# Two cross-attention layers on eight cores, with the 42 dummy products at TensorE's beginning taken out

## The chip, the cores and the metric

The kernel runs on the 8 cores of one Trainium2 chip in one launch. Each core takes 4 of the 32 batch entries, and the cores exchange nothing. The time is that of the slowest core, in microseconds (us) on the device. In the profile a die is cores 0 to 3 or cores 4 to 7.

## The reference

Two layers follow each other on 32 sequences of 64 tokens with 256 features. The first attends from `x` to the concatenation of `ctx` and `x` with 16 heads of 16 features and a mask, adds the residual, normalizes, and applies a gelu MLP of 1024. The second reads the result as 64 channels by 256 positions, normalizes it, and attends to `ctx` with 8 heads of 64.

```python
h = jnp.concatenate([x, latents], axis=1)
q = (latents @ q_w + q_b); kv = (h @ kv_w + kv_b)
attn = jax.nn.softmax(jnp.where(full_mask, q @ k.T / DH, -jnp.inf))
attn_out = (attn @ v) @ out_w + out_b + residual
out = gelu(rmsnorm(attn_out, postnorm_w) @ mlp_w1 + mlp_b1) @ mlp_w2 + mlp_b2 + residual
...
q = Wq @ xn + bq; k, v = Wkv @ context + bkv
att = softmax(einsum('nhqc,nhkc->nhqk', q * scale, k * scale))
out = input + Wo @ einsum('nhqk,nhkc->nhqc', att, v) + bo
```

(The reference, condensed: the sums over heads and the reshapes are left out.)

## The kernel before

The work is written as steps, and a table `ORDER` gives for each engine the order of its steps by hand. An engine goes through its steps one after the other. Each step waits on counting semaphores until the steps and loads that it needs are done. A table `BANKS` says which of the eight PSUM banks each product goes to.

The names at the beginning are these. SyncE's queue (SP) issues all loads in the order `h0 h1 sm wq msk wv ctx l1w w2 w1 xq wo2`. `h0` and `h1` are the two halves (by feature) of the transposed tokens with the weights of K, and land in the tiles `hk0` and `hk1`. `sm` is a tile of small vectors (`small`), `wq` the weights of the queries, `wv` those of the values with an identity for transposes (`wvi`).

TensorE's (PE's) steps begin `K.1.0 K.0.0 K.0.1 Q.0 Q.1 K.1.1 s.0.0 s.0.1 V.0 WS s.1.0 s.1.1 t0.0.1`. `K.m.kt` is one product of 512 columns for half `m` of the keys from feature half `kt`. `Q.m` is two products of 256 columns. `s` are the first layer's scores (a mask product of one row, then products of 32 rows), `V` its values, `WS` a product of weights for the second layer, and `t0` transposes of the probabilities. `K.1.0` and `K.0.0` need `h0` alone, `K.0.1` needs `h1`, and `Q.0` needs `wq` too. All matrix operands here are 32-bit floats, and one such product shows as two records in the trace.

VectorE (DVE) begins with `qbs8`, `qs` (small scalings) and `mk` (the mask), then `Ke.0` and `Qe.1`, which bring K and Q out of PSUM. ScalarE (ACT) begins with `Qe.0` and `Ke.1`.

Ahead of all this stands a preamble. VectorE writes zeros to a small tile `warm` (line 612), and TensorE waits for it. Then TensorE multiplies a 128 by 128 block of these zeros with itself `WARM` = 42 times, into the first 128 columns of bank 7. Nothing reads the results. Bank 7's first use by a real step is `s.0.3`, the fourth bank of `s.0.0`, and that product overwrites them.

Of the kernel before, what the change touches and what calls it, by code (L numbers as in the profile page):

```python
# [7 lines left out]
BF16 = mybir.dt.bfloat16  # L8
# [17 lines left out]
    SM[_name] = (SMW, _count)  # L26
    SMW += _count
SM_FIRST = SM["ob"][0]
WARM = 42

ORDER = {
# [59 lines left out]
def unit(i):  # L93

    p, hp, ab = i // NH, i % NH // 2, i % 2
    return 2 * p + ab, hp
# [128 lines left out]
def build(nc, h0_d, h1_d, sm_d, msk_d, wq_d, wv_d, ctx_d, l1w_d, xq_d, wo2_d, w1_d, w2_d, out_d):  # L225
    with ExitStack() as es:
        def sb(name, shape, dt=F32):
            return es.enter_context(nc.sbuf_tensor(name, shape, dt))

        def sem(name):  # L230
            return es.enter_context(nc.semaphore(name))

        bank = [es.enter_context(nc.psum_tensor(f"bank{i}", [128, 512], F32)) for i in range(8)]
# [19 lines left out]
        xq, yy = sb("xq", [128, 1024]), sb("yy", [128, 2, 256])  # L253
        xnat = xq[:, 0:512].rearrange("p (u s) -> p u s", u=2)
        mrow = sb("mrow", [128, NB, 64], BF16)
        onesb, warm = sb("onesb", [128, 128], BF16), sb("warm", [128, 2], BF16)
        qs, qbs = sb("qs", [128, 2]), sb("qbs", [128, 2, 2])
        kT, vv = sb("kT", [128, 2, NB, 128]), sb("vv", [128, NB, 256])
        QD = sb("QD", [128, 2, NB, 2, 64])
# [41 lines left out]

        loads = {n: sem(f"d_{n}") for n in LOADS}
        d_out = sem("d_out")
        pool_init, dve_own, warm_init, pool_own = (sem(n) for n in ("pool_init", "dve_own", "warm_init", "pool_own"))
        sems = {e: sem(n) for e, n in (("PE", "pe_steps"), ("DVE", "dve_steps"), ("ACT", "act_steps"),
                                       ("POOL", "pool_steps"))}
        pe_steps, dve_steps, act_steps, pool_steps = sems.values()
# [2 lines left out]
        def steps_of(engine):  # L310
            return order[engine]

        def done(*step):
            return sems[runs[step]], number[step]
# [10 lines left out]
        while any(left.values()):  # L325
            for e in left:
                while left[e] and all(a in seen for a in [*after[left[e][0]], *(
# [4 lines left out]
                    for a in [*after[step], *(before[use] for use in takes[step] if before[use])]:  # L332
                        if runs[a] in sems:
                            sem_a, n = done(*a)
# [52 lines left out]
        def _(e):  # L387
            w = Waits(e, covers)

            def mm(out, lhsT, rhs, start, stop):  # L390
                return e.matmul(out, lhsT, rhs, start=start, stop=stop, skip_group_check=True)  # L391
# [4 lines left out]
                    w.wait_ge(*x)  # L396
                return [bank[place[use]] for use in uses]

            w.wait_ge(warm_init, 1)
            for _ in range(WARM):  # L400
                zeros = warm[:, 0:1].to_broadcast([128, 128])
                mm(bank[7][:, 0:128], zeros, zeros, True, True)
            for name, *key in steps_of("PE"):
                if name == "K":
                    m, kt = key
# [133 lines left out]
                elif name == "Vp":  # L539
                    n, = key  # L540
# [17 lines left out]
                elif name == "S":  # L558
                    i, = key
                    n, hp = unit(i)  # L560
# [41 lines left out]
        def _(e):  # L602
            w = Waits(e, covers)
# [5 lines left out]
                instruction.then_inc(dve_own, 1)  # L609
                e.wait_ge(dve_own, mine[0])  # L610

            e.memset(warm[:, :], 0.0).then_inc(warm_init, 1)
            for name, *key in steps_of("DVE"):
                if name == "mk":
                    w.wait_ge(loads["msk"], 16)
# [140 lines left out]
                elif name == "Vpe":  # L756
                    n, kh = key
# [280 lines left out]
```

## Time and profile before

| | |
|---|---|
| time, median of 3 runs | 118.89 us (118.51 to 118.90) |
| time of the profiled execution | 118.78 us |
| span of its slowest core (core 5) | 116.6 us |
| spans of all cores | 114.7 to 116.6 us |
| TensorE busy | 112.3 us, 96% of the span |
| VectorE, ScalarE, GpSimd busy | 79.0, 75.1, 41.6 us |
| mean granted TensorE clock of the cores | 0.819 to 0.830 |

The time of the profiled execution is 2.2 us above the span of its slowest core, which runs from the core's first instruction to its last. PE is the matrix product engine, PEld its weight load. The granted clock is given as a share of full speed, 2.4 GHz. A row of the timeline begins with the start and the duration of a group of equal instructions, both in us from the core's own start.

### The profile page before, as it was taken

Reading aid. Unit: us, or ns where it says so; the run is one execution under the profiler, and the core shown is the slowest. Engines: PE = TensorE matmul, PEld = TensorE weight load, DVE = VectorE, ACT = ScalarE, POOL = GpSimd, SP = SyncE. Lnnn points to the kernel's source line nnn. Section 1 sums busy time; section 2 is a strip of 40 time slices with the busy share of each in tenths; the row PEclk is TensorE's granted clock in tenths of the full one; section 3 lists DMA queues with packets and bytes.
Section 4 is the critical chain, followed back from the end, with each engine's and each line's share of the span. In section 5 each row is a group of like instructions: output and inputs, shape, how many; then the busy total and the mean of one; then the engine's idle time right before and its main releaser. Section 6 shows DMA issues by size and latency. Waiting matters only on the chain.

```text
span 116.6 us, 2394 instructions; the slowest of 8 cores (114.7 to 116.6 us)
## 1 busy us (share of the span) xinstructions
PE 112.3 (96%) x902; PEld 86.4 (74%) x902; DVE 79.0 (68%) x172; ACT 75.1 (64%) x267; POOL 41.6 (36%) x46
## 2 busy tenths in 40 slices
PE   6979999999999999999999999999999999999990
PEld 6836789855853998996687976769786869859750
DVE  0056677795597880325987999896995888899401
ACT  0036397938897527058989799795889388881600
POOL 1000015359520110010006896295660583398000
PEclk9999875788888888888888888888888888888887
DMA  1999999300000000000000000000000000001001
GB/s 44 285 262 313 328 320 305 136 0 6 0 3 0 6 0 0 0 0 0 0 6 0 0 0 3 6 0 0 0 0 6 0 0 0 6 0 45 0 0 45
DMA packets 1890, 6.19 MB, mean 53 GB/s; under 512 B 340, under 2 KB 600, under 8 KB 1624
## 3 DMA queue, kind: packets, MB, share of 16 engines
q1 hardware_dynamic: 1880, 6.05, 16.6%
q8 instruction: 7, 0.11, 0.4%
q14 instruction: 3, 0.02, 0.1%
HBM read 5.79 MB, written 0.26 MB: 52 GB/s over the span
## 4 chain that ended last, share of the span: by engine, by line
PE 87%; DMA 5%; POOL 3%; DVE 1%; SPq 1%; issue 0%
PE bank L391 68%; PE bank L581 14%; DMA wq<-in_wq 5%; PE bank L456 4%; POOL probs L949 3%; SPq L358 1%; PE bank L482 1%; DVE nm L763 1%; DVE y L788 0%; DVE X L687 0%; SPq L367 0%; DVE rs L770 0%
## 5 line engine op out<-in xcount | busy, mean ns | idle before, releaser
L949 POOL TENSOR_TENSOR probs<-probs,rs 128x512 f32<-128x512 f32 x27 | 29.5, 1115 | 23.8 <-DVE rs L770 23.6
L898 ACT ACTIVATE probs<-bank,nm 128x256 f32<-128x256 f32 x64 | 29.5, 485 | 5.1 <-DVE nm L763 4.2
L763 DVE TENSOR_REDUCE nm<-bank 128x2 f32<-128x512 f32 x32 | 20.8, 680 | 4.0 <-PE bank L391 3.9
L581 PE MATMUL bank<-wvi,probs 128*128 128x128 f32 x128 | 18.9, 309 | 0.0
L391 PE MATMUL bank<-probsT,Vp 128*64 128x256 f32 x128 | 18.4, 442 | 0.0
L581 PEld LDWEIGHTS bank<-wvi,probs 128*128 128x128 f32 x128 | 16.5, 157 | 1.9 <-DVE probs L775 0.6
L391 PEld LDWEIGHTS bank<-probsT,Vp 128*64 128x64 f32 x128 | 9.7, 155 | 6.5 <-issue 1.2
L898 ACT ACTIVATION_READ_ACCUMULATOR probs<-bank,nm 128x1 f32 x64 | 13.9, 217 | 0.0
L925 POOL TENSOR_TENSOR probs<-probs,rs 128x512 f32<-128x512 f32 x6 | 6.2, 1039 | 20.8 <-DVE rs L660 20.8
L906 ACT COPY probsT<-bank 128x512 f32<-128x512 f32 x16 | 8.9, 590 | 6.3 <-PE bank L581 6.3
L820 ACT ACTIVATE probs<-bank,nm 128x128 f32<-128x128 f32 x32 | 11.2, 393 | 2.6 <-DVE nm L654 2.6
L782 DVE COPY probsT<-bank 128x512 f32<-128x512 f32 x16 | 10.5, 681 | 2.4 <-PE bank L581 2.4
L391 PE MATMUL bank<-k1h,q1h 64*128 64x256 f32 x64 | 10.6, 330 | 0.0
L391 PE MATMUL bank<-k1l,q1h 64*128 64x256 f32 x64 | 9.7, 301 | 0.0
L391 PE MATMUL bank<-k1h,q1l 64*128 64x256 f32 x64 | 9.7, 301 | 0.0
L391 PE MATMUL bank<-ynT,w 128*128 128x128 f32 x64 | 9.4, 310 | 0.0
L863 ACT ACTIVATE hm<-bank,small 128x128 f32<-128x128 f32 x16 | 4.6, 371 | 7.3 <-PE bank L391 7.2
L391 PEld LDWEIGHTS bank<-ynT,w 128*128 128x128 f32 x64 | 9.0, 223 | 0.2 <-DVE Vp L759 0.2
L391 PE MATMUL bank<-w,hm 128*128 128x256 f32 x32 | 9.2, 444 | 0.0
L391 PEld LDWEIGHTS bank<-k1h,q1h 64*128 64x128 f32 x64 | 6.9, 215 | 2.5 <-DVE probsT L782 1.6
L391 PEld LDWEIGHTS bank<-w,hm 128*128 128x128 f32 x32 | 6.8, 221 | 1.6 <-issue 0.4
L820 ACT ACTIVATION_READ_ACCUMULATOR probs<-bank,nm 128x1 f32 x32 | 7.5, 233 | 0.0
(98 smaller groups left out, 175.9 us busy)
## 6 DMA issues: line engine op xcount, KB each, us to landing
w<-in_w SPq DMA_DIRECT2D x2, 1024.0 KB, 13.6
hk<-in_h SPq DMA_DIRECT2D x2, 384.0 KB, 4.4
l1w<-in_l1w SPq DMA_DIRECT2D x1, 640.0 KB, 9.3
wo<-in_wo SPq DMA_DIRECT2D x1, 576.0 KB, 16.1
CX<-in_ctx SPq DMA_DIRECT2D x1, 512.0 KB, 6.9
xq<-in_xq SPq DMA_DIRECT2D x1, 512.0 KB, 15.4
wvi<-in_wv SPq DMA_DIRECT2D x1, 320.0 KB, 5.9
wq<-in_wq SPq DMA_DIRECT2D x1, 256.0 KB, 6.0
```

Of the source, the lines that this page charges most:

```text
L358: e.dma_start(hk[kt][:, :], (h0_d, h1_d)[kt][:, :]).then_inc(loads[name], 16)
L391: return e.matmul(out, lhsT, rhs, start=start, stop=stop, skip_group_check=True)
L456: t = e.transpose(pb[:, j * 128:(j + 1) * 128], E0[c][:, r, j, :], ident)
L581: t = e.transpose(pb[:, a:a + 128], probs[:, ring(i, j), qh, kh * 128:(kh + 1) * 128], ident)
L763: e.tensor_reduce(nm1[:, ring(i, j), :], bank[place["S", i, j]][:, :].rearrange("p (q t) -> p q t", q=2), AX.X, ALU.max, negate=True).then ...
L782: e.tensor_copy(probsT[:, ring(i, j), :, :], bank[place["t1", i, j]][:, :].rearrange("p (k q) -> p k q", k=2)).then_inc(dve_steps, 1)
L820: t = e.activation(E0[c][:, r, j, :], bank[place["s", c, r]][:, j * 128:(j + 1) * 128], ACT.Exp, bias=nm0[:, c, k:k + 1], scale=1.0, accum ...
L863: t = e.activation(hm[:, m, u * 128:(u + 1) * 128], bank[place["W1", u, k]][:, i * 128:(i + 1) * 128], ACT.Gelu_apprx_tanh, bias=sm("b1")[ ...
L898: t = e.activation(probs[:, k, qh, :], bank[place["S", i, j]][:, qh * 256:(qh + 1) * 256], ACT.Exp, bias=nm1[:, k, qh:qh + 1], scale=1.0, ...
L906: e.copy(probsT[:, ring(i, j), :, :], bank[place["t1", i, j]][:, :].rearrange("p (k q) -> p k q", k=2)).then_inc(act_steps, 1)
L925: e.tensor_tensor(E0[c][:, r, :, :], E0[c][:, r, :, :], rs0[:, c, 4 * r:4 * r + 4].unsqueeze(2).to_broadcast([128, 4, 128]), ALU.mult).the ...
L949: e.tensor_tensor(probs[:, k, :, :], probs[:, k, :, :], rs1[:, k, :].unsqueeze(2).to_broadcast([128, 2, 256]), ALU.mult).then_inc(pool_ste ...
```

## The change

The two bursts of the preamble go: VectorE no longer clears `warm`, and TensorE no longer waits for that nor multiplies zeros. The tile, its semaphore and the constant go with them.

```diff
-WARM = 42
...
-        onesb, warm = sb("onesb", [128, 128], BF16), sb("warm", [128, 2], BF16)
+        onesb = sb("onesb", [128, 128], BF16)
...
-        pool_init, dve_own, warm_init, pool_own = (sem(n) for n in ("pool_init", "dve_own", "warm_init", "pool_own"))
+        pool_init, dve_own, pool_own = (sem(n) for n in ("pool_init", "dve_own", "pool_own"))
...
-            w.wait_ge(warm_init, 1)
-            for _ in range(WARM):
-                zeros = warm[:, 0:1].to_broadcast([128, 128])
-                mm(bank[7][:, 0:128], zeros, zeros, True, True)
             for name, *key in steps_of("PE"):
...
-            e.memset(warm[:, :], 0.0).then_inc(warm_init, 1)
             for name, *key in steps_of("DVE"):
```

On TensorE, at the program's beginning, this stood before (`warm` is the tile of zeros, `hk0` and `hk1` hold the tokens, `wq` the query weights; a row is one product with its output bank, or several equal ones):

```order
L391 MATMUL bank7<-warm 128x128 x42
L391 MATMUL bank0<-hk0 128x512
L391 MATMUL bank1<-hk0 128x512
L391 MATMUL bank1<-hk1 128x512
L391 MATMUL bank2<-hk0,wq 128x256
L391 MATMUL bank2<-hk1,wq 128x256
```

and this stands there now:

```order
L389 MATMUL bank0<-hk0 128x512
L389 MATMUL bank1<-hk0 128x512
L389 MATMUL bank1<-hk1 128x512
L389 MATMUL bank2<-hk0,wq 128x256
L389 MATMUL bank2<-hk1,wq 128x256
```

The 42 products are gone, so that `K.1.0` (bank 0 from `hk0`) is TensorE's first product. Nothing behind it moved.

On VectorE, at the same place, this stood before (`zb8`, `bq8` and `qs` are small scaled vectors made from `small`):

```order
L612 MEMSET warm 128x1
L629 TENSOR_SCALAR zb8<-small 128x2
L630 TENSOR_SCALAR bq8<-small 128x4
L622 TENSOR_SCALAR gmu<-small 128x1 x2
L623 TENSOR_SCALAR qs<-small 128x2
```

and this stands there now:

```order
L622 TENSOR_SCALAR zb8<-small 128x2
L623 TENSOR_SCALAR bq8<-small 128x4
L615 TENSOR_SCALAR gmu<-small 128x1 x2
L616 TENSOR_SCALAR qs<-small 128x2
```

The one write is gone, and VectorE begins with the small scalings. The other engines and the queue of loads keep their order; only their line numbers moved.

## Rows read from the trace of the kernel before

**Rows 1.** The page: busy time of the engines, and shares of the chain that ended last.
```profile
PE 112.3 (96%) x902; PEld 86.4 (74%) x902; DVE 79.0 (68%) x172; ACT 75.1 (64%) x267; POOL 41.6 (36%) x46
...
PE 87%; DMA 5%; POOL 3%; DVE 1%; SPq 1%; issue 0%
```

**Rows 2.** The chain that ended last on core 5: start, duration, what.
```profile
2.09 5.95 DMA wq<-in_wq
...
8.09 3.63 PE bank L391 x30
...
11.81 7.33 PE bank L391 x87
```

**Rows 3.** The timeline of core 5: start, duration, engine, instructions, idle before.
```profile
0.73 0.85 SPq L358 DMA_DIRECT2D hk<-in_h  x2
...
0.91 3.88 PE L391 MATMUL bank<-warm 128*128 128x128 bf16 x42 [0.91 <-DVE warm L612]
...
4.63 2.79 PE L391 MATMUL bank<-hk 128*128 128x512 f32 x6
...
8.09 1.99 PE L391 MATMUL bank<-hk,wq 128*128 128x256 f32 x8 [0.67 <-DMA wq<-in_wq]
...
9.92 1.02 PE L391 MATMUL bank<-hk 128*128 128x512 f32 x2
...
12.58 2.39 PE L391 MATMUL bank<-wvi,hk 128*128 128x256 f32 x8
```

**Rows 4.** Spans and mean granted clock of cores 0, 3, 5 and 7.
```profile
core 0: 115.9 us, clock 0.829
...
core 3: 116.3 us, clock 0.819
...
core 5: 116.6 us, clock 0.820
...
core 7: 115.4 us, clock 0.826
```

**Rows 5.** The dummies on core 0, then on core 5: ns min/median/max, first and last start.
```profile
L391 PE MATMUL bank<-warm x42: 290/314/314, 0.9 to 5.3; 128*128 128x128 bf16 x42
...
L391 PE MATMUL bank<-warm x42: 219/314/314, 0.9 to 4.6; 128*128 128x128 bf16 x42
```

**Rows 6.** The timeline of core 0, TensorE alone.
```profile
0.91 4.66 PE L391 MATMUL bank<-warm 128*128 128x128 bf16 x42 [0.91 <-DVE warm L612]
5.37 3.37 PE L391 MATMUL bank<-hk 128*128 128x512 f32 x6
8.57 1.90 PE L391 MATMUL bank<-hk,wq 128*128 128x256 f32 x8
```

**Rows 7.** The timeline of core 7, TensorE alone.
```profile
0.91 4.52 PE L391 MATMUL bank<-warm 128*128 128x128 bf16 x42 [0.91 <-DVE warm L612]
5.27 2.79 PE L391 MATMUL bank<-hk 128*128 128x512 f32 x6
7.90 1.89 PE L391 MATMUL bank<-hk,wq 128*128 128x256 f32 x8
```

**Rows 8.** The timeline of core 3, TensorE alone.
```profile
7.65 1.89 PE L391 MATMUL bank<-hk,wq 128*128 128x256 f32 x8
```

**Rows 9.** Loads of `hk` from issue to landing on cores 0, 3 and 5.
```profile
DMA to landing us min/median/max: 3.5/4.4/5.2
...
DMA to landing us min/median/max: 3.5/4.5/5.5
...
DMA to landing us min/median/max: 3.8/4.4/4.9
```

**Rows 10.** Core 5 by stretch: length, busy PE PEld DVE ACT POOL, clock, DMA share, GB/s.
```profile
0.00:2.90 2.90, 1.99 (x19) 1.99 (x20) 0.06 (x1) 0.00 (x0) 0.39 (x5) 1.00 0.19 44
...
8.70:11.60 2.90, 2.90 (x29) 1.90 (x27) 2.07 (x5) 1.96 (x4) 0.00 (x0) 0.95 1.05 315
...
17.40:20.80 3.40, 3.40 (x44) 3.17 (x37) 2.60 (x9) 2.60 (x15) 1.95 (x3) 0.50 0.95 314
```

**Rows 11.** Core 7 in the same stretch as the last of these.
```profile
17.40:20.80 3.40, 3.40 (x42) 3.06 (x39) 3.24 (x8) 3.21 (x20) 2.56 (x3) 0.81 0.99 347
```

## The prediction

> **What bounds the kernel now.** I read the page first. TensorE is busy 96% of the span and carries 87% of the chain that ended last; no other engine passes 68% [rows 1]. So whatever shifts TensorE's work at the beginning tends to reach the end. The chain in order of time says where TensorE is not what is waited for: up to 8.04 us it is the load of `wq` (issued at 2.09, 5.95 long), and from 8.09 us on TensorE follows itself [rows 2]. The dummies are not on that chain. The timeline of core 5, the slowest, shows what lies around them: dummies from 0.91 to 4.79, the three products of `K.1.0 K.0.0 K.0.1` (six records) from 4.63, then 0.67 us idle for `wq`, then Q from 8.09 [rows 3]. The reader is to see that TensorE has nothing real to do before about 4.55 us: `h0` is issued at 0.73 and the first half of `hk` lands 3.8 us later, at 4.53 [rows 3, 9]. The dummies therefore take no time from real work on this core. The question is what they leave behind, which is the clock.
>
> **The clock under the dummies.** Two views disagree. The granted clock reads 1.00 from the first microsecond [rows 10], as if TensorE had been at 2.4 GHz all along. The dummies' own durations say something else. On core 0, 42 of them start between 0.9 and 5.3 us, 4.4 us for 41 intervals, so 107 ns each; 128 columns in 107 ns is 1.2 GHz. On core 5 their last start is at 4.57 us (end 4.79 less the shortest duration, 0.22), and some last 219 ns instead of 314 [rows 3, 5]. With 107 ns at the low level and half of it, 53, at the high one, 3.66 us for 41 intervals needs 27.5 of the longer ones: 2.9 us at 1.2 GHz, then 2.4. The same working on core 7 (last start 5.21) gives 39.5 of them, 4.2 us [rows 7]. On core 0 the low level went on into K, whose six records took 3.37 us against 2.79 on core 7; at half speed half of a stretch is lost, so 1.16 us of K lay at the low level, until 6.5 us, 5.6 us after the first dummy [rows 6, 7]. So the engine starts at the low level and rises 2.9 to 5.6 us after it becomes busy.
>
> The Trainium skill, "TensorE: Matmul & The Clock Gate", Part 1, puts it as "the default state is throttled, and activity releases the throttle". By the granted clock's column alone the change would cost nothing; by this rule the low level moves into the first real products. The durations side with the rule.
>
> **The change part by part.**
>
> (1) The write on VectorE and TensorE's wait for it. VectorE has only 0.06 us of work in the first 2.9 us [rows 10], and TensorE has nothing to do before 4.55 us. Cost and gain are nothing. Were the load not the cover, it would be worth the few tenths up to 0.91 us.
>
> (2) The 42 products. Removing them lets K begin when `h0` is there: 4.55 us instead of 4.63 on core 5, and on core 0 at 0.73 + 3.5, 4.25 us, instead of 5.37 [rows 3, 6, 9]. In itself this brings nothing where Q waits for `wq` anyway.
>
> (3) The low level moves. With both clocks high, from the start of K to the start of Q it takes 2.63 us (core 7, 5.27 to 7.90 [rows 7]). At the low level it costs half a microsecond more for each one spent there. I assume that the rise needs as long after `K.1.0` as it did after the first dummy. The bounds are 2.9 and 5.6 us. I take the mean of cores 5 and 7, 3.55 us, and keep core 0's 5.6 as the tail, since one core of the three worked out shows it. Core 5 then begins Q at 4.55 + 2.63 + 3.55/2 = 8.96 us instead of 8.09, that is 0.87 later. At the bounds it is 8.63 and 9.98, or 0.54 and 1.89 later. The 0.67 us of idle time before Q is used up in this. The second load, `h1`, is issued within the 0.85 us of the pair and lands 4.9 us later at most, so by 6.5; at the low level `K.0.1` is reached no earlier than 7.7, and that wait is gone too. Core 3: 4.25 + 2.63 + 1.78 = 8.66 instead of 7.65, 1.01 later. Core 0: 8.66 instead of 8.57, 0.09 later, as it already pays for a late rise [rows 6, 8, 9].
>
> (4) Does the delay reach the end? From 8.09 on the chain is TensorE [rows 2]. A pair of cores in this same execution tests it: core 0 began Q 0.67 us later than core 7 (8.57 against 7.90) and its span is 0.5 us longer [rows 4, 6, 7]. The loads behind have landed or lie beside TensorE's work, and a later TensorE only gives them more cover. I take the delay whole.
>
> (5) The second level, 0.81. On every core of the trace the granted clock falls from 1.00 to 0.81 soon after 10 us; on core 5 it is 0.95 as a mean over 8.7 to 11.6 [rows 10]. If that fall keeps its place while the work comes 0.87 later, 0.87 us of work goes at 0.81 instead of 1.00, 0.16 us more. If it is counted from TensorE's first work, it comes 3.6 us later (4.55 less 0.91), and V's eight records would take Q's 1.99 us instead of 2.39 (same shape): 0.40 less [rows 3]. I take nothing, between the two, because the real products begin where they did.
>
> By the same page, Part 1, the limiter that gives 13/16 of the clock is driven by current, and zero operands don't trip it. That the fall comes after the real products and not during the dummies agrees with it. By it the fall stays tied to K and Q and the sum stays at 119.65; counted from the dummies it would be 119.25.
>
> Sum on core 5: 116.6 + 0.87 = 117.5; core 3 comes to 117.3 and core 0 to 116.0. So core 5 still sets the time, and 118.78 (the profiled execution's own time, 0.11 below the median of the runs) + 0.87 = **119.65 us**.
>
> **The rivals.** A measurement of this kernel can tell about 0.5%, or 0.6 us, from no change; so slower is above 119.4 and faster below 118.2.
>
> *A. Paid and given back (0.24).* The rise comes early (2.9 us, 0.54 of delay) and the fall to 0.81 comes later (0.40 less): 118.9 us. For it: 0.67 us of idle time before Q is there to take part of the delay [rows 3]. Against it: only with both at their favourable bound does the sum come near zero.
>
> *B. There is no low level to move (0.05).* The granted clock is right, and the 107 ns are a property of the dummies' issue. Then K goes at 2.4 GHz from 4.55, Q still waits for `wq`, and the time is 118.8. Against it: core 0's K is longer as well, with other shapes and types [rows 6, 7].
>
> *C. The stretch at 0.50 goes away (0.08).* On core 5 the clock is 0.50 from 17.4 to 20.8 us, on core 7 it stays at 0.81 with the same work [rows 10, 11]. It costs 3.4 x (1 - 0.50/0.81) = 1.3 us; the cores 3 and 5, at a mean clock of 0.82, are the long ones, and 0 and 7, at 0.83, the short ones [rows 4]. If the shift of the work moved every core out of it, core 5 would come to 116.6 - 1.3 + 0.87 = 116.2, core 3 to 116.0, and core 7 with 0.9 of delay to 116.3: 118.5 us. With the rise at 2.9 us everywhere, core 7 comes to 115.9 and the time to 118.1, faster. It decides when no core is left with the stretch and the delay is under 0.6 us. Against it: it takes all eight cores at once, and nothing in the change makes the stretch before it any busier.
>
> *D. The late rise falls on the deciding core (0.07).* With 5.6 us on core 5, 1.89 later: 120.7 us. Core 0 shows that it occurs; before, it cost 0.6, since most of it lay under the dummies.
>
> **How the numbers follow.** My forecast has 0.56, of which 0.03 lies below 119.4; its own range is 119.3 to 120.3. Slower is 0.53 + 0.07 = 0.60. The same is 0.03 + 0.24 + 0.05 and 0.03 of C's, 0.35. Faster is the remaining 0.05 of C. The range of 118.6 to 120.4 holds the forecast and A and B, and leaves out most of C and D, 0.15, and a little of the forecast's edge.
>
> **What would show it.** In the changed profile `K.1.0` is TensorE's first product, at 4.2 to 4.6 us. Its records last about twice as long at first as the 2.79 us for six allows. Q follows K without an idle stretch for `wq`, at 8.6 to 9.3 us on core 5. The first mask product of `s` shifts by the same amount, and the spans by 0 to 1.5 us, core 0's least. The stretch at 0.50 is still found on some cores. I am wrong if K's records are short from the start (B), if the time between Q and the transposes shrinks with a later fall to 0.81 (A), if no core has 0.50 (C), or if the delay at Q does not come back in the span.

## The result: 11% faster, where a loss was forecast

The changed kernel takes 105.75 us as a median of 3 runs (105.44 to 105.93), against 118.89 us before. The ratio is 0.8905, with a 95% interval of 0.8845 to 0.8965. The forecast was 119.65 us, slower, in a range of 118.6 to 120.4. So the prediction missed both the direction and the size.

The page of the changed kernel, its busy times, its row of the granted clock in 40 slices, and the shares of the chain that ended last:

```profile
PE 95.1 (92%) x860; PEld 71.6 (69%) x860; DVE 78.6 (76%) x171; ACT 74.1 (71%) x267; POOL 41.5 (40%) x46
...
PEclk9999999999999999999999999999999999999999
...
PE 73%; ACT 12%; DVE 9%; DMA 4%; issue 1%
```

VectorE, ScalarE and GpSimd are busy as long as before [rows 1]; TensorE has lost 17.2 us of busy time. The 42 dummies took 3.9 us of that; the rest is the same products, done faster. TensorE now carries 73% of the chain in place of 87%. The reason stands in the spans, and the mean granted clock of every core:

```profile
core 0: 103.1 us, clock 1.000
core 1: 103.7 us, clock 1.000
core 2: 103.2 us, clock 1.000
core 3: 102.4 us, clock 1.000
core 4: 103.1 us, clock 1.000
core 5: 101.9 us, clock 1.000
core 6: 102.1 us, clock 1.000
core 7: 103.5 us, clock 1.000
```

Before, cores 0, 3, 5 and 7 stood at 0.819 to 0.829 [rows 4], and the page of core 5 has this row of the granted clock:

```profile
PEclk9999875788888888888888888888888888888887
```

The fall of the granted clock to 0.81 soon after 10 us doesn't come at all in the changed kernel, on any core. Three stretches of core 5 (length, busy PE PEld DVE ACT POOL, clock, DMA share, GB/s):

```profile
8.70:11.60 2.90, 2.85 (x29) 1.75 (x27) 1.87 (x4) 2.10 (x4) 0.00 (x0) 1.00 1.02 323
17.40:20.80 3.40, 3.40 (x27) 3.12 (x24) 3.27 (x8) 3.40 (x22) 2.28 (x3) 1.00 0.94 327
40.00:60.00 20.00, 19.70 (x170) 16.61 (x168) 14.75 (x37) 16.17 (x57) 5.91 (x7) 1.00 0.01 2
```

The first two answer to [rows 10]: 1.00 in place of 0.95 and 0.50. From 40 to 60 us the changed kernel gets through 170 TensorE records at 1.00. In the same 20 us before it was 141 at 0.81:

```profile
40.00:60.00 20.00, 20.00 (x141) 17.43 (x140) 10.72 (x24) 11.96 (x35) 1.32 (x3) 0.81 0.01 2
```

What was forecast for the beginning did happen, though. TensorE's timelines of cores 0, 3, 5 and 1 (in this order; start, duration, instructions, idle before):

```profile
3.64 5.49 PE L389 MATMUL bank<-hk 128*128 128x512 f32 x6 [3.64 <-DMA hk<-in_h]
8.92 2.31 PE L389 MATMUL bank<-hk,wq 128*128 128x256 f32 x8
...
4.37 4.49 PE L389 MATMUL bank<-hk 128*128 128x512 f32 x6 [4.37 <-DMA hk<-in_h]
8.70 1.89 PE L389 MATMUL bank<-hk,wq 128*128 128x256 f32 x8
...
3.79 4.51 PE L389 MATMUL bank<-hk 128*128 128x512 f32 x6 [3.79 <-DMA hk<-in_h]
8.14 1.89 PE L389 MATMUL bank<-hk,wq 128*128 128x256 f32 x8
...
4.49 5.49 PE L389 MATMUL bank<-hk 128*128 128x512 f32 x6 [4.49 <-DMA hk<-in_h]
9.77 2.10 PE L389 MATMUL bank<-hk,wq 128*128 128x256 f32 x8
```

K's six records take 4.5 to 5.5 us in place of 2.79 (3.37 on core 0), because they begin at the low level, and Q follows them with no wait for `wq`. Forecast were 8.66, 8.66 and 8.96 us for the start of Q on cores 0, 3 and 5. Core 1, now the slowest, was not in the forecast; its Q begins at 9.77. What covers this loss is a gain about ten times as large elsewhere.

### The profile page after: what moved, and what is told of

The parts are those of the page before. It is cut to its first block, busy times and chain, and to the rows that moved or that the text cites. A ratio compares the mean times of both kernels' runs of the same rounds, so it can differ in the third digit from the quotient of the medians.

```text
span 103.7 us, 2309 instructions; the slowest of 8 cores (101.9 to 103.7 us)
## 1 busy us (share of the span) xinstructions
PE 95.1 (92%) x860; PEld 71.6 (69%) x860; DVE 78.6 (76%) x171; ACT 74.1 (71%) x267; POOL 41.5 (40%) x46
## 4 chain that ended last, share of the span: by engine, by line
PE 73%; ACT 12%; DVE 9%; DMA 4%; issue 1%
PE bank L389 59%; PE bank L575 13%; ACT probs L813 11%; DMA hk<-in_h 4%; DVE nm L756 3%; DVE probs L657 2%; DVE probs L768 1%; DVE nm L647 1%; ACT kT L792 1%; PE bank L450 1%; PE bank L476 1%; DVE probsT L775 1%; ACT Vp L882 1%; DVE y L781 0%; DVE X L680 0%
## 5 line engine op out<-in xcount | busy, mean ns | idle before, releaser
L575 PE MATMUL bank<-wvi,probs 128*128 128x128 f32 x128 | 16.3, 278 | 0.5 <-ACT probs L891 0.2
L575 PEld LDWEIGHTS bank<-wvi,probs 128*128 128x128 f32 x128 | 13.8, 141 | 2.7 <-issue 1.2
L389 PE MATMUL bank<-probsT,Vp 128*64 128x256 f32 x128 | 15.4, 385 | 0.0
L891 ACT ACTIVATION_READ_ACCUMULATOR probs<-bank,nm 128x1 f32 x64 | 14.0, 218 | 0.0
L389 PEld LDWEIGHTS bank<-probsT,Vp 128*64 128x64 f32 x128 | 8.6, 136 | 4.9 <-issue 1.0
L389 PE MATMUL bank<-hk 128*128 128x512 f32 x8 | 6.5, 964 | 4.5 <-DMA hk<-in_h 4.5
L775 DVE COPY probsT<-bank 128x512 f32<-128x512 f32 x16 | 10.4, 679 | 0.2
L813 ACT ACTIVATION_READ_ACCUMULATOR probs<-bank,nm 128x1 f32 x32 | 8.7, 273 | 0.0
L389 PE MATMUL bank<-ynT,w 128*128 128x128 f32 x64 | 8.0, 279 | 0.0
L389 PEld LDWEIGHTS bank<-ynT,w 128*128 128x128 f32 x64 | 7.5, 192 | 0.3 <-issue 0.3
L389 PEld LDWEIGHTS bank<-k1h,q1h 64*128 64x128 f32 x64 | 6.2, 186 | 2.2 <-DVE nm L756 0.8
L389 PE MATMUL bank<-w,hm 128*128 128x256 f32 x32 | 7.6, 386 | 0.0
```

The costliest lines, as they stand in the source:

```text
L575: t = e.transpose(pb[:, a:a + 128], probs[:, ring(i, j), qh, kh * 128:(kh + 1) * 128], ident)
L775: e.tensor_copy(probsT[:, ring(i, j), :, :], bank[place["t1", i, j]][:, :].rearrange("p (k q) -> p k q", k=2)).then_inc(dve_steps, 1)
L813: t = e.activation(E0[c][:, r, j, :], bank[place["s", c, r]][:, j * 128:(j + 1) * 128], ACT.Exp, bias=nm0[:, c, k:k + 1], scale=1.0, accum ...
L891: t = e.activation(probs[:, k, qh, :], bank[place["S", i, j]][:, qh * 256:(qh + 1) * 256], ACT.Exp, bias=nm1[:, k, qh:qh + 1], scale=1.0, ...
```

## The experiments

Each group of runs (one letter) was made beside runs of the kernel before on the same chip; g was on another chip than e, f, h and i. This showed at once that the fall is not a fixed property of the kernel before. In 56 of its 81 runs there, one or more cores fell to about 0.82 in the mean, and the run took 117.6 to 120.6 us. In the other 25 all cores stayed at 1.00, and it took 104.6 to 105.5 us. The two cores of a pair (0 and 1, 2 and 3, 4 and 5, 6 and 7) always fell together: 72 of 324 pairs, none split. A single fallen pair sets the time. In the comparison of the section before, all four pairs had fallen in the profiled execution; in the 81 runs there were never more than three, and why that one had four is open. Below, a "fall" is a run in which at least one pair fell; the last column is the range of the runs in which no core fell.

| kernel | dummies | what they hold | runs with a fall | us without a fall |
|---|---|---|---|---|
| before | 42 | zeros | 56 of 81 | 104.6 to 105.5 |
| changed | none | | 0 of 15 | 105.4 to 106.8 |
| e1 | 21 | zeros | 0 of 4 | 105.7 to 106.2 |
| e2 | 42 | ones | 3 of 4 | 105.6 |
| e3, g3 | 84 | zeros | 2 of 10 | 106.8 to 107.1 |
| e4 | 42, behind K | zeros | 0 of 4 | 108.0 to 108.8 |
| f4 | 84, behind K | zeros | 0 of 6 | 110.2 to 111.3 |
| g2 | 60 | zeros | 7 of 7 | none |
| g4 | 110 | zeros | 0 of 6 | 108.5 to 108.7 |
| f2 | 140 | zeros | 0 of 6 | 110.1 to 110.3 |
| h1 | 42 | zeros, real tile | 11 of 14 | 105.0 |
| f3 | 62, from 3.5 us | eight values | 0 of 6 | 107.9 to 108.4 |
| g1, i2 | 42 | two values | 0 of 24 | 104.6 to 105.2 |
| h2 | 60 | two values | 0 of 7 | 105.4 to 105.9 |
| h3 | 34 | two values | 0 of 12 | 104.7 to 105.3 |
| h4 | 32 + 10 | zeros, then two values | 6 of 13 | 105.0 to 105.4 |

**e1, half of the dummies.** The edit to the kernel before:

```diff
-WARM = 42
+WARM = 21
```

> The first 21 dummies stay, which end by about 3.2 us, so that TensorE is idle for a microsecond before K. Theory S (the fall to 0.81 is set off when K's real products begin with TensorE already at its high level): most cores are still at the low level when K begins, so there is no fall to 0.81, the clock is 1.00 in the mean and the time is 105 to 106.5 us. Theory D (the dummies themselves, at any level, bring the fall): 0.81 again, 118 to 120 us. Theory N (the fall comes or stays away by chance from run to run): the kernel before, which runs beside this one, would show times near 106 as well.

Measured: 105.87 us, 1.0111 of the kernel before's runs without a fall (1.0053 to 1.0168), and no fall in 4 runs. TensorE waits for tokens behind the dummies, and K begins at the low level on all eight cores (its six records take 3.38 to 5.49 us). So it is not any dummies that bring the fall. The edit halves their number and lowers the level at K's start, and which of the two counts it does not say. The third theory, chance from run to run, had its sign too, since the kernel before ran at 104.69 and 104.78 us beside this one; it needed the counts that follow.

**e2, ones in place of zeros.**

```diff
-            e.memset(warm[:, :], 0.0).then_inc(warm_init, 1)
+            e.memset(warm[:, :], 1.0).then_inc(warm_init, 1)
```

> The 42 dummies multiply ones in place of zeros. If the dummies' values matter little, as theory S says: the fall to 0.81 at 10 us as before, 118.5 to 119.2 us. If zeros alone have this effect (an engine that is counted as busy but draws nothing, and then takes a large step to real data), ones would soften the step and the time is 106 to 107 us.

Measured: 118.15 us as a median, with falls in 3 of 4 runs, like zeros. All operands being alike is what zeros and ones have in common.

**e3 and g3, 84 dummies.** `WARM = 84`; in the two profiled executions, which had no fall, K begins at 7.2 to 8.5 us.

> 84 dummies end at about 6.9 us on core 5, so K begins 2.3 us later and Q at 9.5 in place of 8.09. Theory S: the fall to 0.81 comes again, about 2 us later than before since it follows K, and the time is 118.9 + 1.4 = 120.3 us, or 120 with the later fall. Theory D: the fall comes at the same 10 to 11 us or earlier, as there are more dummies, 120.3 us.

> The kernel with 84 dummies again, K at 7.3 to 8.1 us: 2 of its 4 runs had falls. Theory E: falls in a smaller part of the runs than with 42 or 60. If its falls come as often as with 42, the start of K does not matter up to here.

Measured: falls in 2 of 4 runs the first time (119.81 and 121.79 us), in none of 6 the second, median 107.00 us. Taken together the fall is rarer than with 42.

**e4 and f4, the dummies behind the first real products.** In the changed kernel's order, 42 or 84 dummies of zeros stand between `K.0.1` and `Q.0`:

```diff
             for name, *key in steps_of("PE"):
+                if (name, *key) == ("Q", 0):
+                    w.wait_ge(warm_init, 1)
+                    for _ in range(WARM):
+                        zeros = warm[:, 0:1].to_broadcast([128, 128])
+                        mm(bank[7][:, 0:128], zeros, zeros, True, True)
```

> The 42 dummies stand between K.0.1 and Q.0. K runs at the low level from 4.5 us as in the changed kernel, the rise comes during K or the dummies, and 2.3 to 4 us of dummies delay Q. Theory S (real products must begin when the level is already high): K begins at the low level, no fall, 105.75 + 2.5 to 3.5 = 108.3 to 109.3 us. If any step from zeros to real products at the high level sets off the fall, Q is such a step: 0.81, and about 122 us. Theory D: the same 122 us.

> 84 dummies of zeros between K.0.1 and Q.0, so that Q surely begins at the high level behind zeros, but behind K at the low level. Theory S: no falls, 108.4 + 2.2 = 110.6 us in every run. If a step from zeros to real products at the high level is enough wherever it stands: some runs at 124 us with pairs at 0.82.

Measured: 108.40 and 111.24 us, no fall in 10 runs. A step from zeros to real products at the high level is not enough wherever it stands. Here it comes at 11 to 15 us, behind K at the low level.

**f1 and i1, the changed kernel again.**

> The changed kernel as it is, beside the kernel before on the same chip. If removing the dummies removes the fall to 0.81: every run at 105 to 106.5 us with all clocks at 1.00, while some runs of the kernel before have pairs of cores at 0.82. If it was chance or the chip, the falls appear here as often as in the kernel before.

Measured: 105.84 us, no fall in 6 runs, while 9 of the 11 runs of the kernel before beside it had one. Chance and the chip are out.

**f2 and g4, 140 and 110 dummies.**

> 140 dummies reach to about 10 us, so that K begins only then, with the clock high for 5 us. Theory E (the fall needs real products at the high level within the first 7 us or so of the span): no falls, 104.7 + 5.3 = 110 us in every run. Theory S (it needs real products to begin on an engine that is already high and has done nothing real): some runs with a pair of cores at 0.82, as in the kernel before, at 122 to 124 us, the rest at 110.

> 110 dummies, K at about 9 us, between 84 (falls) and 140 (none in 6 runs). Theory E: no falls or hardly one, 108.3 us. If the fall depends on zeros followed by real products and 140 was luck: half of the runs at 121 us.

Measured: 110.19 and 108.57 us, no fall in 12 runs. K begins at the high level behind zeros in both, at 10.4 to 11.8 us with 140 and at 9.0 to 10.0 with 110. So that alone does not suffice either. Either K must begin early or the zeros must be few; the edit changes both.

**g2, 60 dummies.**

> 60 dummies of zeros, K at about 6 us at the high level. Theory E: falls in most runs, 118 to 119 us, the rest at 105.5.

Measured: falls in 7 of 7 runs, 120.24 us. The spans and clocks of its profiled execution, in which one pair fell:

```profile
core 0: 102.4 us, clock 1.000
core 1: 103.4 us, clock 1.000
core 2: 102.1 us, clock 1.000
core 3: 103.3 us, clock 1.000
core 4: 117.8 us, clock 0.821
core 5: 116.8 us, clock 0.830
core 6: 102.6 us, clock 1.000
core 7: 103.3 us, clock 1.000
```

This is the price of the fall inside one execution of one kernel: 14 us. Two stretches of core 4, which fell, and then the same of core 0, which did not:

```profile
5.00:10.50 5.50, 5.50 (x36) 3.92 (x34) 2.58 (x12) 1.50 (x2) 0.00 (x0) 1.00 0.95 266
...
40.00:60.00 20.00, 20.00 (x133) 17.38 (x133) 10.50 (x25) 11.54 (x33) 1.32 (x3) 0.81 0.00 1
```

```profile
5.00:10.50 5.50, 5.50 (x34) 3.70 (x32) 2.58 (x12) 1.93 (x3) 0.00 (x0) 1.00 0.90 252
...
40.00:60.00 20.00, 19.73 (x169) 16.65 (x168) 14.22 (x36) 16.18 (x57) 5.38 (x6) 1.00 0.00 1
```

Up to 10.5 us the two cores look alike. From 40 to 60 us one does 133 records and the other 169. Once the fall has come the clock does not return to full speed before the end, and a core that got past the beginning runs 90 us of dense real products at 1.00.

**f3, 62 dummies on eight alternating values.** Each eighth column of a tile of 128 by 128 gets its own value, another one in the lower partitions. Sixteen writes ahead move the first dummy to 3.48 us.

```diff
-            e.memset(warm[:, :], 0.0).then_inc(warm_init, 1)
+            for k in range(8):
+                v = (1.37, -0.83, 1.71, -1.19, 0.67, -1.53, 0.91, -1.93)[k]
+                t = e.memset(warm[0:64, k:128:8], v)
+                t = e.memset(warm[64:128, k:128:8], -0.77 * v)
+            t.then_inc(warm_init, 1)
```

> The dummies multiply eight alternating values, other ones in the lower half of the partitions, in place of zeros; 62 of them, from about 2 to about 7 us. Theory P (the step from operands that are all alike, which change nothing in the array, to real data): no falls, 107 us in every run. If only the early high level counts, falls in about as many runs as with 84 zeros (2 of 4), at 120 us.

Measured: 108.16 us, no fall in 6 runs. As K began only at 8.3 to 9.5 us, where zeros seldom or never bring a fall either, this settled nothing.

**g1, 42 dummies on two alternating values, at the old time.**

```diff
-sb("warm", [128, 2], BF16)
+sb("warm", [128, 128], BF16)
...
-                zeros = warm[:, 0:1].to_broadcast([128, 128])
+                zeros = warm[:, :]
...
-            e.memset(warm[:, :], 0.0).then_inc(warm_init, 1)
+            e.memset(warm[:, 0:128:2], 1.37)
+            e.memset(warm[:, 1:128:2], -0.83).then_inc(warm_init, 1)
```

> 42 dummies as in the kernel before, but on two alternating values in place of zeros, at the same time as there (from about 1 us). Theory E (the fall needs real products at the high level early in the span, by about 8 us; what the dummies hold is nothing to it): falls in most runs, 118 us, the others 104.8. Theory P (it needs the step from operands that are all alike to real data): no falls, 104.8 to 105.2 us in every run, and this would be the best version of all.

Measured: 104.83 us, no fall in 12 runs, beside 13 falls in 17 runs of the kernel before. The theory that only the early high level counts fell here. The timeline of core 1, the slowest:

```profile
1.06 4.24 PE L391 MATMUL bank<-warm 128*128 128x128 bf16 x42 [1.06 <-DVE warm L613]
5.13 2.79 PE L391 MATMUL bank<-hk 128*128 128x512 f32 x6
8.88 1.99 PE L391 MATMUL bank<-hk,wq 128*128 128x256 f32 x8 [0.95 <-DMA wq<-in_wq]
```

It has the early high level, K's short 2.79 us and the wait for `wq`, all as in the kernel before [rows 3], and a clock of 1.00 to the end.

**h1, the same instructions on zeros.** g1 changed the way of reading the operands and started 0.15 us later. Here only the two values go back to zero:

```diff
-            e.memset(warm[:, 0:128:2], 1.37)
-            e.memset(warm[:, 1:128:2], -0.83).then_inc(warm_init, 1)
+            e.memset(warm[:, 0:128:2], 0.0)
+            e.memset(warm[:, 1:128:2], 0.0).then_inc(warm_init, 1)
```

> The kernel with 42 dummies on a tile of 128 by 128 with two strided writes ahead, the same instructions and times as with alternating values, but the tile holds zeros. Theory P (the values): falls in most runs, 118 to 120 us, the rest at 104.8. Theory A (what counts is how the operands are read, one element again and again or a real tile, or the later start by 0.15 us): no falls, 104.8 us.

Measured: 118.49 us, falls in 11 of 14 runs. Between g1 and h1 two constants differ, and the chip. i2 below is g1's kernel on h1's chip, with no fall in 12 runs, so the constants decide. The spans of cores 0 to 3 of h1's profiled execution:

```profile
core 0: 102.8 us, clock 1.000
core 1: 101.9 us, clock 1.000
core 2: 116.0 us, clock 0.828
core 3: 115.4 us, clock 0.827
```

**h2, 60 dummies on two values.**

> 60 dummies on alternating values; with zeros 60 gave falls in 7 of 7 runs, on at least one pair of cores. Theory P: no falls, 105.6 us in every run. If values only make the fall rarer, some runs at 120 us.

Measured: 105.74 us, no fall in 7 runs, where zeros had 7 in 7. The zeros (g2) ran on the other chip; the kernel before fell beside them in 13 of 17 runs and beside h2 in 20 of 30.

**h4, 32 dummies on zeros and 10 on two values.**

```diff
-                zeros = warm[:, :]
+                zeros = warm[:, 128:129].to_broadcast([128, 128]) if i < 32 else warm[:, 0:128]
```

(Columns 128 and 129 of the tile hold zeros, the others the two values.)

> 32 dummies on zeros, then 10 on alternating values, just ahead of K. Theory P1 (the step from like operands to real data within an instant counts): the last 10 soften it, no falls, 105 us. Theory P2 (what the core has drawn over the first microseconds counts): 10 products of 53 to 107 ns are too few, falls in about as many runs as with zeros, 118 to 120 us.

Measured: falls in 6 of 13 runs, 6 of 52 pairs, against 14 of 56 pairs in h1. Ten do not remove the fall, so what TensorE multiplies in the last moment ahead of K does not decide alone. Whether they make it rarer is within the scatter of such counts.

**h3 and i2, the version that beats both.** 34 dummies, and 42 again beside the changed kernel.

> 34 dummies on alternating values, which end at 4.2 to 4.7 us, about when the first tokens land. No falls. K begins up to 0.9 us earlier, but Q waits for its weights, and on cores whose clock rises late K is longer. I expect 104.6 to 105.0 us, no difference to 42 that can be measured.

> The changed kernel, run on the same chip as the next one: 105.8 us, no falls.

> The kernel with 42 dummies on alternating values beside the changed kernel: 104.8 us, no falls, 1.0 us or 1% below it, as the low level is again spent before the first real product.

Measured: h3 104.84 us, no fall in 12 runs. On one chip, the changed kernel took 106.16 us and the one with 42 dummies on two values 104.86 us, no fall in either, in 6 and 12 runs. Against the fall-free runs of the kernel before these are ratios of 1.0115 (1.0044 to 1.0185) and 0.9994 (0.9970 to 1.0018). So the early high level is worth 1.3 us, 1.2%, as long as it is not bought with zeros. In the profiled executions of the two, Q begins at 9.41 us without dummies and at 8.35 with them as a mean of the eight cores, and the spans are 103.3 and 102.2 us.

## Why the prediction was wrong

**What bounds the kernel.** Right as to TensorE and the wait for `wq`. It was right in a larger sense than it was used: a kernel that is 96% TensorE answers to a change of TensorE's clock over its whole length, and I applied this to 0.87 us only.

**Step 1, the write and the wait.** Nothing, as said.

**Step 2, K begins with its load.** It begins at 3.64, 4.37 and 3.79 us on cores 0, 3 and 5, forecast at 4.25, 4.25 and 4.55, since the tokens landed 0.6 and 0.8 us earlier than forecast on cores 0 and 5, and 0.1 later on core 3. Right in kind.

**Step 3, the low level moves under K.** Right in kind, and too small: Q was forecast at 8.66, 8.66 and 8.96 us on cores 0, 3 and 5 and began at 8.92, 8.70 and 8.14. On core 5, on which the sum was made, it came only 0.05 us later than before. The time goes by the slowest core, though, and on cores 0, 1, 2 and 7 all of K ran at the low level (5.49 us), so that core 1 began Q at 9.77. The term was 0.87 us; with no fall on either side it measures 1.3 us (i1 and i2). The durations of the dummies were the right view to trust over the column of the granted clock.

**Step 4, the delay reaches the end.** Between i1 and i2 the start of Q differs by 1.06 us and the span by 1.2 us, as means of the eight cores, so nothing behind absorbs it. Right.

**Step 5, the level of 0.81, is the step that failed.** The prediction asked when the fall comes and weighed 0.16 us against 0.40. It took for granted that it comes, as it stood on every core of the trace, and that the real products bring it. The runs show that the dummies, and what they hold, decide whether it comes. Without them it came in none of 15 runs, with them in 56 of 81, at a price of 13 to 14 us. The size could have been read from the rows: at 0.81 for all but the first 10 of 116.6 us, a kernel that is 96% TensorE has up to 0.19 x 106 = 20 us at stake, and one sentence on "what if it does not fall" would have been a rival with the largest price of all. It was missing.

The Trainium skill, "TensorE: Matmul & The Clock Gate", Part 1, was cited for the limiter at 13/16 being driven by current and not tripped by zero operands. By the same passage a die with three busy cores is taken to this level soon after and held there while the load lasts. In the runs here the load lasted on all eight cores for 90 us and the clock stayed at 1.00, in 15 of 15 runs without dummies; what fell were pairs of cores, not dies. There the measurement decides. That zeros don't trip it agrees with the rows as long as the zeros run (the granted clock is 1.00 up to 10.5 us in g2), but it leads the other way than I took it: the kernel with zeros ahead is the one that falls.

**The rivals.** None had the outcome. B is refuted by K's long records, and A's later fall did not come. D's late rise did occur, on core 1: its Q began at 9.77 us, where D had 9.98 on core 5. C, the stretch at 0.50 going away, is true of the profile, but as a part of the larger thing: core 5 of the changed kernel goes through the same stretch at 1.00, and by the prediction's own sum it is 1.3 us of 13.

**What is shown and what is not.** Shown by intervention: whether the fall comes depends on what the dummies hold, like values or alternating ones (h1 against g1 and i2, with the same instructions at the same time; h2 against g2). On zeros it depends on their number and place too: 42 and 60 ahead of the first real products bring it often, 84 seldom, and 21, 110, 140 or those behind K never did.

Argued only: that the real products must start early and with the clock high. e1, f2 and g4 fit this, but they change the number of zeros as well. Core 0 of the kernel before speaks against it as a condition for each core: it ran the first 1.16 us of K at the low level, by the prediction's working, and fell. Argued only, too: that the cause is the size of the step in what the array draws, from like operands to real data at full clock, and that alternating values make this step small. No run measured current, and h4 speaks against a step from one product to the next, as ten alternating products just ahead of K left falls in 6 of 13 runs.

Open is why 84 dummies seldom bring it and 110 never did. Open too is what picks the pair. In the profiled execution of g2 the pair that fell began K 0.21 us apart (6.59 and 6.80 us on the cores' own clocks), while the three others were 0.8 to 1.2 us apart. In h1 it was 0.02 us, but there another pair began at the same time and stayed at 1.00, one core of it at the low level. In the kernel before, the four fallen pairs were 0.03 to 0.44 us apart. That two cores must step together fits most of this, and it was not tried.

## What to carry to other kernels

When a trace shows a granted clock below full on all cores for nearly all of the span, price first what it costs over the whole span and ask what could take it away, before any term of a microsecond. Where TensorE is kept busy ahead of the first real product, try values that differ from column to column in place of zeros or ones; here that took two writes and kept the early high level, 104.8 us against 105.8 to 106.2 without dummies and about 118 with zeros. Look at the clocks of all cores in several runs, since one profile may show one of two outcomes.

## What the runs showed of the hardware

The value of operands whose products nobody reads changed the time of a kernel by 13%: the same instructions took 118.49 us on zeros, as a median of 14 runs of which 3 took 105.0, and 104.83 and 104.86 us on 1.37 and -0.83 (h1; g1, i2).

The granted clock fell in pairs of neighbouring cores, in 72 of 324 pairs of the kernel before and never in one core of a pair alone. In the profiled executions it fell between 9 and 12 us. A core that had fallen stayed at 0.81 or below for the remaining 100 us of its span (core 5 of the kernel before at 0.50 from 17.4 to 20.8 us [rows 10]); cores that passed the first 12 us stayed at 1.00.
